# Graph layers on one core: constants set up ahead of the first block, mix by TensorE, two accumulators

**Profiler page.** How to read it: one execution, slowest core, us unless ns; L and a number is a source line. 1 busy time by engine, 2 the same in 40 slices (tenths; PEclk the granted TensorE clock), 3 DMA queues, 4 the chain that set the end, 5 groups by cost and what they waited for, 6 DMA issues and landing times.

```text
span 1596.1 us, 23371 instructions
## 1 busy us (share of the span) xinstructions
PE 1510.1 (95%) x8438; PEld 571.7 (36%) x8438; DVE 1413.3 (89%) x2024; ACT 1044.8 (65%) x1280; POOL 883.0 (55%) x303
## 2 busy tenths in 40 slices
PE   8899999899999968999999999999999999899997
PEld 3444444344444432232232323223232323344443
DVE  4787778899999979999999999999999999899894
ACT  1444435999999975555655565565556555988983
POOL 2434333011111118999999999999999997000000
PEclk9999999999999988999999999999999999999999
DMA  8878888888888851222222222222222225688881
GB/s 337 328 293 291 329 309 308 323 317 327 324 321 317 316 210 54 83 103 82 105 80 92 94 87 100 82 104 80 96 90 92 94 86 220 248 300 305 317 296 46
DMA packets 45017, 318.69 MB, mean 200 GB/s; under 512 B 5121, under 2 KB 5122, under 8 KB 6786
## 3 DMA queue, kind: packets, MB, share of 16 engines
q1 hardware_dynamic: 39026, 273.91, 46.7%
q10 hardware_dynamic: 5904, 43.52, 7.0%
HBM read 273.37 MB, written 44.04 MB: 199 GB/s over the span
## 4 chain that ended last, share of the span: by engine, by line
PE 62%; DVE 17%; ACT 12%; issue 5%; DMA 1%; POOL 1%; ACTq 0%; DVEq 0%; SPq 0%
PE ps L449 15%; PE ps L661 12%; PE ps L618 12%; PE ps L631 11%; PE ps L708 4%; DVE work L1447 3%; ACT work L836 3%; PE ps L499 2%; DVE work L1510 2%; DVE ring L1509 2%; DVE ring L1502 2%; ACT work L840 1%; ACT work L830 1%; DMA ring<-in_adjT_dram 1%; DVE work L1320 1%
## 5 line engine op out<-in xcount | busy, mean ns | idle before, releaser
L415 POOL TENSOR_TENSOR work<-work,ring 128x1536 f32<-128x1536 f32 (+1 forms) x256 | 741.8, 3120 | 11.5 <-DVE work L1447 11.5
L1447 DVE SCALAR_TENSOR_TENSOR work<-ps,wn,ring 128x512 f32<-128x512 f32 x1024 | 678.4, 741 | 17.5 <-ACT ps L958 14.8
L618 PE MATMUL ps<-work,en 128*1 128x512 f32 x1024 | 265.9, 595 | 8.0 <-DVE work L1447 8.0
L661 PE MATMUL ps<-work,gat 128*32 128x512 f32 x1280 | 265.5, 593 | 4.8 <-POOL work L415 4.8
L631 PE MATMUL ps<-work,gat 128*32 128x512 f32 x512 | 262.5, 594 | 6.2 <-ACT work L1005 6.2
L620 PE MATMUL ps<-work,wd_m 128*3 128x512 f32 x512 | 263.1, 596 | 0.0
L619 PE MATMUL ps<-work,wd_h 128*2 128x512 f32 x512 | 263.1, 595 | 0.0
L643 PE MATMUL ps<-ring,wd_a 128*3 128x512 f32 x512 | 262.4, 594 | 0.0
L661 PE MATMUL ps<-work,wp 128*32 128x512 f32 x512 | 261.7, 593 | 0.0
L449 PE MATMUL ps<-ring,xa 128*128 128x512 f32 x512 | 230.8, 605 | 16.1 <-DMA ring<-in_adjT_dram 11.1
L708 PE MATMUL ps<-work,xt 128*128 128x512 f32 x512 | 227.4, 602 | 6.2 <-ACT work L1057 5.6
(11 more groups left out here) (224 smaller groups left out, 2765.6 us busy)
## 6 DMA issues: line engine op xcount, KB each, us to landing
ring<-in_adjT_dram SPq DMA_DIRECT2D x152, 1024.0 KB, 6.9
ring<-in_adj_dram SPq DMA_DIRECT2D x64, 1024.0 KB, 4.8
s_kept<-work ACTq DMA_DIRECT2D x40, 1024.0 KB, 7.8
work<-s_kept SPq DMA_DIRECT2D x40, 1024.0 KB, 5.0
out_dram<-stage SPq DMA_DIRECT2D x8, 256.0 KB, 5.6
xt<-in_x_T_dram ACTq DMA_DIRECT2D x1, 1536.0 KB, 6.5
xa<-in_x_nat_dram SPq DMA_DIRECT2D x1, 1024.0 KB, 12.3
wp<-in_wpack_dram SPq DMA_DIRECT2D x1, 704.0 KB, 14.9
```

The costliest lines, as they stand in the source:

```text
L415: nc.gpsimd.tensor_tensor(tau2[:, nt % NTAU, 0:k, :], tau[:, nt % NTAU, 0:k, :], a.unsqueeze(1).broadcast_to([P, k, CH]), ALU.mult).then_i ...
L618: mm(bank[5][h * FO:h * FO + 1, :], en[:, nt, h:h + 1], tau[:, slot, h, :], **flags)
L661: last = mm(bank[4][h * FO:(h + 1) * FO, :], g, tau2[:, slot, h, :], **flags)
L1447: v.scalar_tensor_tensor(out=tau[:, nt % NTAU, h, :], in0=bank[h], scalar=wn[:, nt, h:h + 1], in1=a, op1=ALU.mult, op0=ALU.is_lt if h == M ...
```

**Timings so far.**

- time, median of 3 runs: 1597.96 us (1597.07 to 1598.31)
- profiled execution, its own time: 1597.92 us
- its span in the profile: 1596.1 us
- mean granted TensorE clock: 0.984 of full
- busy share of the span: TensorE, VectorE, ScalarE, GpSimd: 95%, 89%, 65%, 55%
- TensorE clock granted from 40 to 50 us, and from 50 to 60 us: 0.66 and 1.00
- TensorE busy from 60 to 100 us: 39.16 of 40 us
- longest wait of TensorE's products for a load, 20 to 300 us: 4.5 us

**Reference program.**

```python
def _L0_gnn_ref(t, x, A, alpha, W, b):
    a = alpha[0]
    A_prime = a * A
    diag = jnp.diagonal(A_prime) + (1.0 - a)
    A_prime = A_prime.at[jnp.arange(N), jnp.arange(N)].set(diag)
    out_degree = A_prime.sum(axis=1)
    inv_deg = jnp.where(out_degree == 0.0, 0.0, 1.0 / out_degree)
    x = inv_deg[:, None] * A_prime @ x
    x = x @ W.T + b
    return jax.nn.relu(x)
...
x = _layernorm(x + _L0_gnn_ref(L0_gnn_t, x, adj, L0_gnn_alpha, L0_gnn_W, L0_gnn_b), axis=-1)
```

**Modification.** TensorE's `setup` is split, so that the spread of the row of constants stands ahead of the first block; the two small loads of constants move from SyncE's queue to the head of ScalarE's; VectorE's `setup` and ScalarE's part in it move ahead of their first blocks. VectorE's mix is taken out: ScalarE keeps W times (1 - alpha) in `w0x`, and TensorE adds the features times `w0x` to the projection in PSUM. The products of a chunk go to bank 0 or bank 3 in turn, and the transposed result to bank 1.

```diff
+        def l0_acc(c):
+            return bank[3] if c % 2 else bank[0]
+        w0x = vnext[:, 0, 0:F]
...
@@ block.sync
-            sp.dma_start(rp[:, :], rpack).then_inc(s_rp, 16)
-            sp.dma_start(cp[:, :], cpack).then_inc(s_cp, 16)
             sp.dma_start(wp[:, :], wpack).then_inc(s_wp, 16)
...
@@ block.tensor
-            def setup():
+            def spread_rows():
                 pe.wait_ge(s_rp, 16)
                 pe.wait_ge(s_ones, 1)
                 mm(bank[1][:, 0:REND], ones[0:1, :], rp[0:1, :], start=True, stop=True).then_inc(s_bc_ps, 1)
+            def setup():
                 pe.wait_ge(s_wp, 16)
                 pe.wait_ge(s_att, 1)
...
             def l0_project(c):
-                pe.wait_ge(l0_mixed, c + 1)
+                if c == 0:
+                    pe.wait_ge(s_xt, 16)
+                    pe.wait_ge(s_w0x, 1)
+                else:
+                    pe.wait_ge(l0_xt_kept, c)
+                if c == 2:
+                    pe.wait_ge(s_xt_rest, 16)
+                pe.wait_ge(l0_acc_taken, c + 1)
                 for t in range(TPC):
-                    last = mm(bank[1][:, t * P:(t + 1) * P], agg2[:, t * P:(t + 1) * P], wp[:, W0T:W0T + F],
-                              start=True, stop=True)
+                    q = slice(t * P, (t + 1) * P)
+                    mm(bank[1][:, q], agg2[:, q], wp[:, W0T:W0T + F], start=True, stop=False)
+                    last = mm(bank[1][:, q], xt[:, c * CH + t * P:c * CH + (t + 1) * P], w0x, start=False, stop=True)
                 last.then_inc(l0_proj, 1)
...
-                transpose(bank[3], xb[:, c * CH:(c + 1) * CH], l0_tr)
+                transpose(bank[1], xb[:, c * CH:(c + 1) * CH], l0_tr)
...
-                    if tail and b == 0:
-                        pe.wait_ge(l0_acc_taken, c)
+                    if tail and b == 0 and c > 1:
+                        pe.wait_ge(l0_acc_taken, c - 1)
                     if not tail and b < RING:
                         pe.wait_ge(s_xa[b], 16)
-                    products(bank[0], xa, b, l0_mult)
+                    products(l0_acc(c), xa, b, l0_mult)
...
+            spread_rows()
             l0_chunk(0, tail=False)
...
@@ first block of the second layer
-                        pe.wait_ge(l0_acc_taken, NCH)
+                        pe.wait_ge(l0_acc_taken, NCH - 1)
...
@@ block.scalar
+            act.dma_start(rp[:, :], rpack).then_inc(s_rp, 16)
+            act.dma_start(cp[:, :], cpack).then_inc(s_cp, 16)
             act.preload_act_table_set(LN_EXP)
...
-            l0_copy(0)
             act.wait_ge(s_bc_ps, 1)
             fn(bc[:, :], bank[1][:, 0:REND], ACT.Copy).then_inc(s_bc, 1)
-            act.wait_ge(s_wd_ps, 1)
-            fn(wd[:, :, :].rearrange("p h m -> p (h m)"), bank[2], ACT.Copy).then_inc(s_wd, 1)
-            fn(ws, bank[3][:, 0:2 * HEADS], ACT.Copy).then_inc(s_wd, 1)
-            act.dma_start(xt[:, 2 * CH:], x_T[:, 2 * CH:]).then_inc(s_xt_rest, 16)
             act.wait_ge(s_consts, 1)
...
             fn(dtmp[:, 1, :], dtmp[:, 1, :], ACT.Exp, scale=nk).then_inc(s_dsig, 1)
+            l0_copy(0)
+            act.wait_ge(s_wd_ps, 1)
+            fn(wd[:, :, :].rearrange("p h m -> p (h m)"), bank[2], ACT.Copy).then_inc(s_wd, 1)
+            fn(ws, bank[3][:, 0:2 * HEADS], ACT.Copy).then_inc(s_wd, 1)
+            fn(w0x, wp[:, W0T:W0T + F], ACT.Copy, scale=oma).then_inc(s_w0x, 1)
+            act.dma_start(xt[:, 2 * CH:], x_T[:, 2 * CH:]).then_inc(s_xt_rest, 16)
...
-                    act.wait_ge(l0_mixed, c)
-                fn(bank[3], bank[0], ACT.Copy, scale=bc[:, R_AL:R_AL + 1]).then_inc(l0_acc_taken, 1)
+                    act.wait_ge(l0_proj, c)
+                fn(agg2[:, :], l0_acc(c), ACT.Copy, scale=bc[:, R_AL:R_AL + 1]).then_inc(l0_acc_taken, 1)
...
-                fn(xt[:, chunk(c)], bank[3], ACT.Copy).then_inc(l0_xt_kept, 1)
+                fn(xt[:, chunk(c)], bank[1], ACT.Copy).then_inc(l0_xt_kept, 1)
...
@@ block.vector
-            def l0_mix(c):
-                dve.wait_ge(l0_acc_taken, c + 1)
-                v.scalar_tensor_tensor(out=agg2[:, :], in0=xt[:, c * CH:(c + 1) * CH], scalar=oma, in1=bank[3],
-                                       op0=ALU.mult, op1=ALU.add).then_inc(l0_mixed, 1)
...
+            setup()
             for c in range(NCH):
-                if c > 0:
-                    l0_mix(c - 1)
                 l0_add(c, 1, 1)
...
                 l0_add(c, 4, 2)
                 if c == 0:
-                    setup()
                     dve.wait_ge(s_xt, 16)
...
-            l0_mix(NCH - 1)
             kept_cut(0, 0, fresh=True)
```

More of the change, by code:

```diff
@@ L227, in gnn_layers_kernel @@
         dve_order, act_order = sem("dve_order"), sem("act_order")
-        l0_mult, l0_sum, l0_fold, l0_acc_taken, l0_mixed, l0_deg, l0_proj, l0_var, l0_seed, l0_norm, l0_tr, \
+        l0_mult, l0_sum, l0_fold, l0_acc_taken, l0_deg, l0_proj, l0_var, l0_seed, l0_norm, l0_tr, \
             l0_xt_kept, l0_x_kept = (sem("l0_" + n) for n in (
-                "block_multiplied", "block_summed", "rows_folded", "acc_taken", "mixed", "degree", "projected",
+                "block_multiplied", "block_summed", "rows_folded", "acc_taken", "degree", "projected",
                 "variance", "rstd_seed", "normed", "transposed", "xT_kept", "x_kept"))
@@ L253, in gnn_layers_kernel @@
         s_sel = sem("selections")
+        s_w0x = sem("first_weight_scaled")
         l0_copied, l0_sum_g, l0_added, l0_half, l0_rstd = (
@@ L460, in l0_project, with l0_transpose, l0_chunk @@
             def l0_project(c):
-                pe.wait_ge(l0_mixed, c + 1)
+                if c == 0:
[6 more added lines that the diff above has]
+                pe.wait_ge(l0_acc_taken, c + 1)
                 for t in range(TPC):
-                    last = mm(bank[1][:, t * P:(t + 1) * P], agg2[:, t * P:(t + 1) * P], wp[:, W0T:W0T + F],
-                              start=True, stop=True)
+                    q = slice(t * P, (t + 1) * P)
+                    mm(bank[1][:, q], agg2[:, q], wp[:, W0T:W0T + F], start=True, stop=False)
+                    last = mm(bank[1][:, q], xt[:, c * CH + t * P:c * CH + (t + 1) * P], w0x, start=False, stop=True)
                 last.then_inc(l0_proj, 1)
-            def l0_transpose(c, first):
-                if not first:
-                    pe.wait_ge(l0_xt_kept, c)
+            def l0_transpose(c):
                 pe.wait_ge(l0_norm, c + 1)
-                transpose(bank[3], xb[:, c * CH:(c + 1) * CH], l0_tr)
-            def l0_chunk(c, tail, first_tail=False):
+                transpose(bank[1], xb[:, c * CH:(c + 1) * CH], l0_tr)
+            def l0_chunk(c, tail):
                 for b in range(NBLK):
                     block_loaded(pe, 0, c, b)
-                    if tail and b == 0:
-                        pe.wait_ge(l0_acc_taken, c)
+                    if tail and b == 0 and c > 1:
+                        pe.wait_ge(l0_acc_taken, c - 1)
                     if not tail and b < RING:
                         pe.wait_ge(s_xa[b], 16)
-                    products(bank[0], xa, b, l0_mult)
+                    products(l0_acc(c), xa, b, l0_mult)
                     if not tail and b == RING + 1:
@@ L487, in l0_chunk @@
                     if tail and b == 5:
-                        l0_transpose(c - 1, first_tail)
+                        l0_transpose(c - 1)
+            spread_rows()
             l0_chunk(0, tail=False)
@@ L492, in _ @@
             pe.wait_ge(s_wd, 2)
-            l0_chunk(1, tail=True, first_tail=True)
+            l0_chunk(1, tail=True)
             for c in range(2, NCH):
@@ L548, in l1_chunk @@
                     if first and b == 3:
-                        l0_transpose(NCH - 1, False)
+                        l0_transpose(NCH - 1)
                     if tail and b == 0:
```

**Effect.** The edit hardly moved the run time (-0.42%).

| kernel | time, median | kernel before beside it | ratio, 95% interval |
|---|---|---|---|
| changed, first 5 runs | 1590.08 us (1589.46 to 1596.96) | 1597.96 us | 0.9958, 0.9942 to 0.9975 |
| changed, 4 more runs | 1591.58 us (1589.42 to 1592.20) | 1599.31 us | 0.9947, 0.9931 to 0.9964 |

The changed kernel is faster by 7.9 and 7.7 us. What the two have in common is put down to the change; where they differ is told with them.

A forecast was written before the change was run, and what follows sets the result against it. It took a chain of releases, VectorE's cut behind the setup and then a load, to bound the first layer's first chunk, and TensorE later chunk ends. 5.4 + 2.4 + 1.3 = 9.1 us gave 1588.9 us, 8 in 10 between 1586 and 1593.

The forecast's parts named there:

- VectorE's cut moves up to the end of GpSimd's sum, at 30.0 us: First layer's first chunk: with setup ahead, VectorE's cut of block 4, started at 35.66, waits only for GpSimd's second sum.
- The load behind it lands at 39.1 us, half a microsecond later than by its old duration, and 5.4 us are gained: Load for the second chunk's first block: starts at about 32.3, lands at 39.1 with half a microsecond allowed; 5.4 us gained.
- TensorE's wait shrinks to 1 us and its clock stays up, worth 2.4 us: Second chunk's first block: after an estimated 1 us wait it takes 3.44 in place of 5.87 us, another 2.4 us.
- At a later chunk end the second accumulator gives 1.06 us and the mix on TensorE costs 0.89 us, net 0.17 us: First layer's later chunk ends, bound by TensorE: second accumulator removes 1.06 us, doubled projection costs 0.89 us, net 0.17 us.
- Eight such ends are worth 1.3 us: First layer's eight chunk ends: net 0.17 us a chunk, about 1.3 us in all.
- VectorE's mix falls away off the path: VectorE in the first layer: removing its mix lies off the path; no gain was counted for it.
- Later layers only start sooner: Layers behind the first: they only start sooner; no further gain was counted.
- It ends slower if the row of constants, which TensorE now awaits ahead of its first block, lands late: TensorE's first block: starts near 14.4 instead of 6.6 us, time about 1600 us; slower by over 0.2% had chance 0.04.

**Why the prediction was right in its outcome, and which of its steps failed.**

The changed kernel took 1590.08 us against 1597.96 (ratio 0.9958, 0.9942 to 0.9975) and in a second series 1591.58 against 1599.31 (0.9947, 0.9931 to 0.9964). Predicted were 1588.9 us, from 1586 to 1593. Two executions of the changed kernel were recorded by the profiler, called its first and second record here.

**The main cause is the setup of the constants leaving the first chunk.** Moved alone, with VectorE's mix and the single accumulator kept, it took 1593.44 us against 1599.31, which is 5.9 of the 7.7 us; the last residual of the first layer then began 6.5 us earlier, as early as in the second record of the whole change (264.50 against 264.79 us). The mechanism, with one accumulator, is a start of the second chunk that waits for the later of two things: the load of its first block, which waits for VectorE's cut of a block, and ScalarE's scaling of the accumulator. The setup held up the cut, and through the cut both of them: ScalarE takes the logarithm and exponential of the cut block ahead of its scaling. In the changed kernel the second accumulator takes the second of the two waits away. With VectorE's setup put behind the cut, and TensorE's share of it behind the chunk's last block, the kernel gained nothing (ratio 0.9996, 0.9987 to 1.0006): the cut began at 30.19 in place of 35.66 us, but ScalarE, kept by TensorE's late share, was now done last, at 44.16 us, and the second chunk began at 44.30. With ScalarE's scaling put ahead as well the second chunk began at 40.39 us and the kernel took 1594.99 us against 1599.27 (0.9974, 0.9964 to 0.9984), although the constants still came late.

Step by step:

- *VectorE's cut moves up to the end of GpSimd's sum, at 30.0 us.* Right: it began at 30.56 and 30.87 us in the two records, straight behind that sum.
- *The load behind it lands at 39.1 us, half a microsecond later than by its old duration, and 5.4 us are gained.* This step failed in size. The load took 7.6 us, against 6.28 before, and the second chunk began at 40.68 and 40.97 us, which is 3.9 and 3.6 us gained. The forecast also set a landing against a start of TensorE: before, the load had landed at 44.31 and TensorE began at 44.55 us, so its own figures give 5.2 us. The load of the rest of the transposed features, 1.5 MB, ran beside it. With that load issued later the block's load took at most 5.4 us, TensorE ran from one chunk into the next without a wait, and the kernel took 1587.78 us, 3.8 us less than the changed kernel beside it; 2.1 us of these stand at the end of the first layer, against the second record. The Trainium skill, page "DMA: Bandwidth & Descriptors", section "Issuing engines are not separate DMA queues", says that transfers started by different engines run on the same 16 DMA engines and interleave. The trace agrees: 7.59 us with the other queue's load beside it, at most 5.4 us without.
- *TensorE's wait shrinks to 1 us and its clock stays up, worth 2.4 us.* This failed in part. The wait was 2.1 us. In the first record the first block behind it took 5.37 us, only 0.5 us less than the 5.87 us of before, as the clock fell again: it was granted at 0.50 (1.2 GHz) from 41 to 44 us. In the second it stayed at 1.00, and the block took 3.67 us, a gain of 2.2 us. The blocks behind short waits at later chunk ends took 3.67 us too, so 2.2 us was all that a shorter wait could give.
- *At a later chunk end the second accumulator gives 1.06 us and the mix on TensorE costs 0.89 us, net 0.17 us.* Right: a chunk took 30.58 in place of 30.77 us, 0.19 less. With the mix given back to VectorE and the two accumulators kept, a chunk took 29.69 us, so the second accumulator gives 1.08 us and the mix on TensorE costs 0.89 us.
- *Eight such ends are worth 1.3 us.* This failed in its count. At the first end TensorE had waited for a load and not for ScalarE, so the second accumulator removed nothing there, while the longer projection cost its 0.89 us. Seven ends at 0.18 us less 0.9 us make 0.4 us.
- *VectorE's mix falls away off the path.* Right for the kernel before. With the two accumulators and the mix given back to VectorE, TensorE never waited for it in the first layer, and that kernel took 1586.54 us against 1598.62, 12.1 us less than before. So the mix on TensorE cost more than it gave here.
- *Later layers only start sooner.* This failed for the recorded executions. The second layer, unchanged in its work, took 274.9 us from the first to the last of its eight message products at a mean granted clock of 0.95 (first record), 272.1 us at 0.97 (before) and 269.7 us at 0.99 (second record). The first record, 4.8 us ahead at the end of the first layer, lost 2.8 us there; the second, 6.2 us ahead, won 2.4 us.
- *It ends slower if the row of constants, which TensorE now awaits ahead of its first block, lands late.* It did not: TensorE spread the row from 2.36 us on and began its first block at 6.87 us.

With the measured sizes the sum for the second record is 3.58 us for the start, 2.20 us for the clock of the first block and 0.4 us for the chunk ends, 6.2 us in all; the records differ by 270.96 - 264.79 = 6.17 us at that place. The median gains, 7.9 and 7.7 us, are 1.5 to 1.7 us more. The second layer's clock is of that size and moves that way in the second record; that it makes up the rest in all runs is argued from the records, not shown, since only some executions were recorded. So part of the nearness to 1588.9 us was luck: of the 9.1 us forecast the first layer gave 6.2 in the second record and 4.8 in the first, and the rest of the measured gain came from a place where the forecast expected nothing. For the same reason the 2.7 us of the mix and the accumulators alone, with the setup put back (1596.59 against 1599.31 us), are shown for 1.06 us, at the end of the first layer, and open for the rest.

**What to carry to other kernels.**

When a wait is taken away, look at once for the next one that holds the same start: here the start hung on a load and on an accumulator, and with the load's release early but the scaling of the accumulator at 44.16 us nothing was gained. Work that is moved ahead brings its own transfers along, and a large one that nobody needs yet should not start beside the one that everybody waits for. A second accumulator and a mix moved to TensorE are two changes: timed apart, the one gained 1.08 us at a chunk end and the other cost 0.89 us, so the better kernel has the first without the second.

**What the runs showed of the hardware.**

VectorE's first operation of the setup, 32 x 128 elements, took 4.03 us in the kernel before, from 26.04 to 30.07 us, and 0.27 us in the changed one at 7.10 us. In the kernel before a sum of GpSimd ran from 25.49 to 30.00 us. The timeline of the kernel before, VectorE:

```profile
26.04 4.03 DVE L1117 TENSOR_SCALAR attd<-ones,cp 32x128 f32<-32x128 f32 x1
...
30.23 0.28 DVE L1117 TENSOR_SCALAR attd<-ones,cp 32x128 f32<-32x128 f32 x1
```

The operation ended with GpSimd's, and the next of its kind took 0.28 us. With the setup put back and the rest of the change kept, the same operation again took 4.03 us, from 26.63 to 30.66 us, beside a sum of GpSimd from 26.09 to 30.59 us; with VectorE's setup behind the cut, when GpSimd stood still, it took 0.28 us. So about 3.7 us were a wait of VectorE within an instruction, which the profile shows as busy time. The Trainium skill, page "SBUF — State Buffer", section "Who interferes with whom", says that a `tensor_scalar` of VectorE can enter a two-port mode and then contend with GpSimd for a shared pair of ports, and that whoever issues first holds the pair for its whole instruction while the other is blocked. The trace agrees, with 4.03 against 0.28 us.

Little of this reached the cut. TensorE came to its own share of the setup only at 30.05 us, behind six blocks of products, and then waited 0.95 us for VectorE. The timeline of the kernel before, TensorE:

```profile
30.05 0.91 PE L438 MATMUL ps<-rp,ones 1*128 1x387 f32 x2
31.92 1.10 PE L441 MATMUL ps<-attd,wp 128*128 128x512 f32 x2 [0.95 <-DVE sc L1122]
```

VectorE's last steps of the setup then waited 1.97 and 0.74 us for ScalarE, which first copied what TensorE's share had given. So, by the 0.95 us, the cut would have come an estimated 1 us earlier without the blocked instruction, and not 3.7 of the 5.1 us by which it moved up.

After waits of nearly one length TensorE's clock fell in some records and stayed up in others. At the start of the second chunk, the block behind a wait of 2.15 and of 2.37 us took 5.37 us, with a granted clock of 0.83 from 40 to 50 us; the block behind a wait of 2.13 and of 2.20 us took 3.67 us, with 1.00. A block behind no wait took 3.44 us at the full clock of 2.4 GHz.
